# A three-layer graph attention network: the first layer norm kept in PSUM, its two halves transposed apart, and all FFN low halves on VectorE

**Profiler page.** How to read it: one execution, slowest core, us unless ns; L and a number is a source line. 1 busy time by engine, 2 the same in 40 slices (tenths; PEclk the granted TensorE clock), 3 DMA queues, 4 the chain that set the end, 5 groups by cost and what they waited for, 6 DMA issues and landing times.

```text
span 1708.2 us, 34859 instructions
## 1 busy us (share of the span) xinstructions
PE 1560.8 (91%) x10560; PEld 1407.6 (82%) x10560; DVE 1398.3 (82%) x3536; ACT 1218.4 (71%) x2100; POOL 1171.0 (69%) x1570
## 2 busy tenths in 40 slices
PE   3789999999999899999999999989999999999994
PEld 2688888888888888988888898879888888888883
DVE  4778887888888788878888888888888888888862
ACT  4667777877777677767776776767777776777753
POOL 2556776777676666666665665676878778777777
PEclk9899999999999999999999999999999999999997
DMA  6422224223321321121112112212121221212201
GB/s 206 130 93 81 87 76 136 88 75 105 114 79 50 114 85 50 51 99 51 51 65 85 50 51 99 75 50 75 63 99 63 75 75 63 99 63 80 83 26 50
DMA packets 72924, 137.13 MB, mean 80 GB/s; under 512 B 7200, under 2 KB 44960, under 8 KB 72736
## 3 DMA queue, kind: packets, MB, share of 16 engines
q1 hardware_dynamic: 72736, 134.90, 23.1%
HBM read 101.33 MB, written 33.55 MB: 79 GB/s over the span
## 4 chain that ended last, share of the span: by engine, by line
DVE 38%; PE 25%; issue 24%; POOL 6%; ACT 4%; DVEq 1%; DMA 1%; POOLq 0%; ACTq 0%; SPq 0%
PE ps_acc L791 9%; PE ps_hid L726 8%; DVE score L867 6%; DVE hid_lo L945 5%; PE ps_turn L740 5%; DVE h L924 5%; DVE h L929 4%; DVE dot_junk L853 4%; DVE dot_junk L856 3%; POOL h_b L461 3%; DVE y L900 3%; ACT hid_hi L639 2%; DVE stats L909 2%; PE ps_turn L803 2%; DVE mv L913 2%
## 5 line engine op out<-in xcount | busy, mean ns | idle before, releaser
L791 PE MATMUL ps_acc<-w_hi,hid_hi 128*128 128x256 f32 x1536 | 444.2, 289 | 17.5 <-DVE hid_lo L945 17.3
L791 PE MATMUL ps_acc<-w_lo,hid_hi 128*128 128x256 f32 x1536 | 435.7, 284 | 0.0
L791 PE MATMUL ps_acc<-w_hi,hid_lo 128*128 128x256 f32 x1536 | 434.4, 283 | 0.0
L632 ACT ACTIVATE hid<-ps_hid,b_col 128x512 f32<-128x512 f32 x384 | 263.5, 686 | 196.5 <-PE ps_hid L726 196.5
L726 PE MATMUL ps_hid<-ht_hi,w_hi 128*128 128x512 f32 x768 | 316.5, 412 | 0.0
L791 PEld LDWEIGHTS ps_acc<-w_hi,hid_hi 128*128 128x128 f32 x1536 | 291.1, 190 | 23.1 <-DVE hid_lo L945 23.0
L726 PE MATMUL ps_hid<-ht_hi,w_lo 128*128 128x512 f32 x768 | 305.8, 398 | 0.0
L726 PE MATMUL ps_hid<-ht_lo,w_hi 128*128 128x512 f32 x768 | 304.7, 397 | 0.0
L791 PEld LDWEIGHTS ps_acc<-w_hi,hid_lo 128*128 128x128 f32 x1536 | 293.4, 191 | 0.0
L791 PEld LDWEIGHTS ps_acc<-w_lo,hid_hi 128*128 128x128 f32 x1536 | 292.7, 191 | 0.0
L434 POOL TENSOR_TENSOR var<-mv,eps_t 128x2 f32<-128x2 f32 x224 | 69.5, 310 | 321.8 <-DVE mv L913 321.7
(11 more groups left out here) (63 smaller groups left out, 3583.7 us busy)
## 6 DMA issues: line engine op xcount, KB each, us to landing
adj_t<-in_adj SPq DMA_DIRECT2D x16, 1024.0 KB, 6.6
x_mid<-x_new SPq DMA_DIRECT2D x32, 512.0 KB, 3.0
no_edge<-masks SPq DMA_DIRECT2D x32, 512.0 KB, 4.1
x_t<-x_mid SPq DMA_DIRECT2D x32, 512.0 KB, 3.9
x_res<-x_mid SPq DMA_DIRECT2D x32, 512.0 KB, 4.9
x_t<-in_x SPq DMA_DIRECT2D x16, 512.0 KB, 6.2
masks<-no_edge SPq DMA_DIRECT2D x16, 512.0 KB, 2.8
x_res<-in_x SPq DMA_DIRECT2D x16, 512.0 KB, 7.0
```

The source lines that it names most:

```text
L632: nc.scalar.activation(hid[:, k % G_RING, :], ps_hid[k % F1_BANKS][:, :], ACT.Gelu, bias=b1_col[:, u.layer, k:k + 1]).then_inc(hid_set, st ...
L791: mm = nc.tensor.matmul(ps_acc[pair][:, half * D:(half + 1) * D], g[:, k, cols], w[:, k, :], start=(n == 0), stop=(n == len(terms) - 1))
```

**Old kernel.**

| what | value |
| --- | --- |
| median of 3 runs | 1708.08 us (1707.8 to 1710.87) |
| the profiled execution's own time | 1709.94 us |
| its span in the trace | 1708.2 us |
| TensorE (PE) busy | 1560.8 us, 91% of the span |
| VectorE (DVE) busy | 1398.3 us, 82% |
| ScalarE (ACT) busy | 1218.4 us, 71% |
| GpSimd (POOL) busy | 1171.0 us, 69% |
| mean granted TensorE clock | 0.983 of full speed |

**Computes.**

```python
mask = adj + eye(n) > 0
for l in range(3):
    si, sj = x @ attn_w[l, :d], x @ attn_w[l, d:]
    s = si[:, :, None] + sj[:, None, :] + attn_b[l]
    s = where(s >= 0, s, 0.2 * s)
    attn = softmax(where(mask, s, -inf), axis=-1)
    agg = einsum('bij,bjd->bid', attn, x)
    h = layernorm(x + agg, g1[l], beta1[l])
    ff = gelu(h @ W1[l] + b1[l]) @ W2[l] + b2[l]     # 256 -> 1024 -> 256
    x = layernorm(h + ff, g2[l], beta2[l])
out = layernorm(x_in + x)
```

**Modification.** The sum x + agg is no longer written to a tile `y1`: it is written back into its `ps_acc` bank, the moments are read from there, the first of the two affine steps also writes the bank, and only the second writes `h` in SBUF. `feed` therefore waits for `h` of the pair whose bank it takes, not for the sum. On VectorE the affine steps of the first pair move ahead, into the FFN loop behind the third score, and the second pair's sum and moments go ahead of the two `shifts`. On TensorE `turn_h` of the first pair goes ahead of `feed` 2, and the spreading of the scores moves by one FFN row. VectorE makes all eight low halves, and `feed` takes them in order. On ScalarE all four leaky steps go ahead of the four exponentials. Left out below: the constant `POOL_LO`, the tile `y1` and the renamed semaphores.

```diff
@@ -35,7 +35,6 @@
 UNIT = 16
 F1_BANKS = 3
 G_RING = 4
-POOL_LO = (2, 5)
 AGG_AFTER = (2, 3, 7, 7)
...
@@ -231,7 +228,6 @@
         rstd3_set = sem("rstd3_set")
         normed3 = sem("normed3")
 
-        VEC_LO = [k for k in range(FT) if k not in POOL_LO]
         N_PARAMS = 5
 
         def staged(n):
...
@@ -246,6 +242,15 @@
 
             both = adj_t[:, :, :].bitcast(F32).rearrange("p (s h) (g d) -> p s (h g) d", s=2, d=D)
             return both[:, u.parity]
+
+        def acc(t):
+            return ps_acc[t // 2][:, t % 2 * D:(t % 2 + 1) * D]
+
+        def y2_row(t):
+            return y2[:, t, :]
+
+        def x_first_row(u):
+            return lambda t: x_first(u)[:, t, :]
 
         def last(u):
             return u.layer == L - 1
...
@@ -479,14 +484,6 @@
                     pool.wait_ge(x_new_set, u.at + steps(t + 1, NT))
                     tt(x_first(u)[:, t, :], x_new[:, t, :], x_first(u)[:, t, :], ALU.add)\
                         .then_inc(y3_set, steps(1, NT))
-
-            def hidden_lo(u, n):
-                k = POOL_LO[n]
-                if n == 0 and u.has_before():
-                    pool.wait_ge(ff_done, u.at)
-                pool.wait_ge(hid_hi_set, u.at + steps(k + 1, FT))
-                tt(hid_lo[:, k, :], hid[:, k % G_RING, :], hid_hi[:, k, :], ALU.subtract)\
-                    .then_inc(hid_lo_pool, steps(1, len(POOL_LO)))
 
             nc.gpsimd.memset(ident[:, :], 0.0).then_inc(ident_set, 1)
             nc.gpsimd.memset(eye_int[:, :], 0).then_inc(ident_set, 1)
...
@@ -527,13 +524,9 @@
                     scale2(prev, 0)
                     scale2(prev, 1)
                 if u:
-                    hidden_lo(u, 0)
-                if u:
                     add_b2(u)
                 if old and last(old):
                     scale3(old, 1)
-                if u:
-                    hidden_lo(u, 1)
                 if v:
                     rstd_of(v.at, 0, moments1, mv1, var1, rstd1, rstd1_set, 4)
                 if prev:
...
@@ -577,19 +570,18 @@
                 nc.scalar.activation(no_edge[:, :, :], adj_t[:, :, :], ACT.Relu, bias=BIG, scale=-BIG)\
                     .then_inc(masked, UNIT)
 
-            def exps(u, pair):
-
-
-                for t in (2 * pair, 2 * pair + 1):
+            def exps(u):
+
+
+                for t in range(NT):
                     act.wait_ge(scored, u.at + steps(t + 1, NT))
                     nc.scalar.activation(score[:, t, :], score[:, t, :], ACT.Prelu, bias=s_i[:, t:t + 1],
                                          alpha=SLOPE).then_inc(leaked, steps(1, NT))
-                if pair == 0:
-                    act.wait_ge(shifted, u.at + UNIT)
-                    if u.has_before():
-                        act.wait_ge(turned, u.at)
-                        act.wait_ge(recip_set, u.at)
-                for t in (2 * pair, 2 * pair + 1):
+                act.wait_ge(shifted, u.at + UNIT)
+                if u.has_before():
+                    act.wait_ge(turned, u.at)
+                    act.wait_ge(recip_set, u.at)
+                for t in range(NT):
 
                     act.wait_ge(leaked, u.at + steps(t + 1, NT))
                     nc.scalar.activation(prob[:, t, :], score[:, t, :], ACT.Exp, bias=shift[:, t:t + 1],
...
@@ -622,10 +614,7 @@
                     free = k - G_RING
                     back = u.at if free >= 0 else u.at - UNIT
                     free %= FT
-                    if free in POOL_LO:
-                        act.wait_ge(hid_lo_pool, back + steps(POOL_LO.index(free) + 1, len(POOL_LO)))
-                    else:
-                        act.wait_ge(hid_lo_vec, back + steps(free + 1, FT))
+                    act.wait_ge(hid_lo_set, back + steps(free + 1, FT))
                 act.wait_ge(hid_done, u.at + steps(k + 1, FT))
                 if k == 0 and u.is_first():
                     act.wait_ge(b1_in, 16)
...
@@ -694,8 +683,7 @@
                     weight_hi(2 * v.layer)
                 if w:
                     split_x(w)
-                    for pair in range(NP):
-                        exps(w, pair)
+                    exps(w)
                 if w and w.is_first():
                     weight_hi(0)
                 if v:
...
@@ -776,18 +764,15 @@
                     pe.wait_ge(w_lo_set, 2 * u.layer + 2)
                 if half == 0 and next_unit:
 
-                    pe.wait_ge(y1_set, next_unit.at + steps(2 * pair + 2, NT))
+                    pe.wait_ge(h_set, next_unit.at + steps(2 * pair + 2, NT))
                 cols = slice(t * P, (t + 1) * P)
 
-                terms = [(g, w, k) for k in VEC_LO + list(POOL_LO)
+                terms = [(g, w, k) for k in range(FT)
                          for g, w in ((hid_hi, w2_hi), (hid_hi, w2_lo), (hid_lo, w2_hi))]
                 for n, (g, w, k) in enumerate(terms):
                     if t == 0 and n % 3 == 0:
 
-                        if k in POOL_LO:
-                            pe.wait_ge(hid_lo_pool, u.at + steps(POOL_LO.index(k) + 1, len(POOL_LO)))
-                        else:
-                            pe.wait_ge(hid_lo_vec, u.at + steps(k + 1, FT))
+                        pe.wait_ge(hid_lo_set, u.at + steps(k + 1, FT))
                     mm = nc.tensor.matmul(ps_acc[pair][:, half * D:(half + 1) * D], g[:, k, cols], w[:, k, :],
                                           start=(n == 0), stop=(n == len(terms) - 1))
                 if half:
...
@@ -820,14 +805,16 @@
                     for t in range(NT):
                         if v and AGG_AFTER[t] == k:
                             aggregate(v, t)
-                    if w and k == 5:
+                    if w and k == 6:
                         spread_sj(w)
                 if u:
                     feed(u, 0, v)
                     feed(u, 1, v)
+                if v:
+                    turn_h(v, 0)
+                if u:
                     feed(u, 2, v)
                 if v:
-                    turn_h(v, 0)
                     turn_h(v, 1)
                 if u:
                     feed(u, 3, v)
...
@@ -897,16 +884,15 @@
                     dve.wait_ge(x_res_in, u.at + UNIT)
                 for half in range(2):
                     t = 2 * pair + half
-                    v_.scalar_tensor_tensor(out=y1[:, t, :], in0=ps_acc[pair][:, half * D:(half + 1) * D],
-                                            scalar=recip[:, t:t + 1], in1=x_res[:, t, :],
+                    v_.scalar_tensor_tensor(out=acc(t), in0=acc(t), scalar=recip[:, t:t + 1], in1=x_res[:, t, :],
                                             op0=ALU.mult, op1=ALU.add).then_inc(y1_set, steps(1, NT))
 
-            def moments(at, pair, ready, y, stats, mv, signal):
+            def moments(at, pair, ready, row, stats, mv, signal):
 
                 for half in range(2):
                     t = 2 * pair + half
                     dve.wait_ge(ready, at + steps(t + 1, NT))
-                    v_.bn_stats(stats[:, t, :], y[:, t, :]).then_inc(signal, steps(1, 8))
+                    v_.bn_stats(stats[:, t, :], row(t)).then_inc(signal, steps(1, 8))
                 for half in range(2):
                     t = 2 * pair + half
                     dve.wait_ge(signal, at + steps(4 * pair + 1 + half, 8))
...
@@ -921,12 +907,12 @@
                     dve.wait_ge(h_turned, u.at)
                     dve.wait_ge(h_b2_set, u.at)
                 for t in (2 * pair, 2 * pair + 1):
-                    v_.scalar_tensor_tensor(out=h[:, t, :], in0=y1[:, t, :], scalar=mv1[:, t, 0:1],
+                    v_.scalar_tensor_tensor(out=acc(t), in0=acc(t), scalar=mv1[:, t, 0:1],
                                             in1=g1_bc[:, u.layer, :], op0=ALU.subtract, op1=ALU.mult)\
                         .then_inc(centered1, steps(1, NT))
                 for t in (2 * pair, 2 * pair + 1):
                     dve.wait_ge(centered1, u.at + steps(t + 1, NT))
-                    v_.scalar_tensor_tensor(out=h[:, t, :], in0=h[:, t, :], scalar=rstd1[:, t:t + 1],
+                    v_.scalar_tensor_tensor(out=h[:, t, :], in0=acc(t), scalar=rstd1[:, t:t + 1],
                                             in1=beta1_bc[:, u.layer, :], op0=ALU.mult, op1=ALU.add)\
                         .then_inc(h_set, steps(1, NT))
...
@@ -940,10 +926,8 @@
                 if k == 0 and u.has_before():
                     dve.wait_ge(ff_done, u.at)
                 dve.wait_ge(hid_hi_set, u.at + steps(k + 1, FT))
-
-                following = min([j for j in VEC_LO if j > k] + [FT])
                 v_.tensor_tensor(hid_lo[:, k, :], hid[:, k % G_RING, :], hid_hi[:, k, :], ALU.subtract)\
-                    .then_inc(hid_lo_vec, steps(following - k, FT))
+                    .then_inc(hid_lo_set, steps(1, FT))
 
             def residual2(u, pair):
...
@@ -958,46 +942,47 @@
 
             def slot(old, prev, u, v, w):
                 if old and last(old) and not u:
```

(27 more changed lines are left out.)

**Outcome.** Change in run time: +7.9%.

The changed kernel takes 1844.57 us (median of 4 runs, 1838.69 to 1846.43) against 1707.94 us: a ratio of 1.079, with a 95% interval of 1.0763 to 1.0817. It is 136.6 us slower, 12 us above the predicted 1833 us and inside the range of 1770 to 1880 us.

A forecast was written before the change was run, and what follows sets the result against it. TensorE was taken to set the 33.07 us slot, VectorE close behind. A start 3.3 us later, less 0.53 us given back, grows it about 2.8 us; some 47 slots give 130, taken as 125: 1833 us, range 1770 to 1880.

The forecast's parts named there:

- The start of the second FFN matmul: TensorE's start, waiting for first-pair h behind VectorE's third score, low halves and affine steps: 920.8 instead of 917.46, 3.3 us later.
- The price of the affine steps: Four affine steps on VectorE ahead of the second FFN matmul: twice 0.89 = 1.8 us.
- GpSimd's hold on VectorE: GpSimd's low half stops delaying a dot (1.51 us); its b2 additions (3.63 us) start 1.5 us sooner; delay about the same.
- What is given back behind that start: Behind the second FFN matmul's start, the 0.53 us wait for the second transpose of h is saved each slot.

**Why the prediction was right.**

**The main cause.** In nearly every slot TensorE now waits for VectorE to finish `h` of the first pair before its second FFN matmul may take the bank: 3.58 us in one slot where it did not wait at all, 161 us in the execution. It pays again after the wait, since the granted clock then falls from 1.0 to half, for some 3 us in one slot: filling the wait with 26 matmuls that nobody needs brought the kernel from 1844.6 to 1771.3 us, so 73 us of the loss are the clock's. Against both stand about 88 us of older waits that the change removed, which leaves 146 us, near the measured 136.6: those for the transposes of `h` fell from 54.9 to 6.6 us, for the scores' spreading from 39.0 to 12.5, for the low halves from 17.3 to 3.6.

**The start of the second FFN matmul: right.** The prediction held that this start would hang on VectorE, behind the third score, two more low halves and four affine steps, 3.3 us later than before. From the first low half of the slot it is 2.96 us later (16.59 against 13.63 us). The rows of VectorE overlap by some 0.08 us each, so the two low halves moved the third score by 1.17 us and the affine steps took 1.59 us behind it, where the prediction added the full 1.4 and 1.8 us. The price of the affine steps was right: 0.88 and 0.87 us for two, as in SBUF without GpSimd beside them (0.89 and 0.87 us before). That they now read PSUM is what keeps it, for GpSimd's `x_new` runs beside them there: with the sum put back in SBUF and the order kept, the first two took 1.92 us.

**GpSimd's hold on VectorE: right in sum.** The prediction had that delay unchanged: GpSimd's low half would hold up no dot any more, but its additions of b2 would move up beside the dots. Before, beside the dot of 1.51 us (start, duration, operation, count):
```profile
908.65 1.49 POOL L488 TENSOR_TENSOR hid_lo<-hid,hid_hi 128x512 fp32r<-128x512 f32 x1
...
910.36 0.94 DVE L856 CUSTOM_DVE_ANT_0 dot_junk<-x_t,attn_w_bc 128x256 bf16<-128x256 f32 x1
...
911.23 1.20 DVE L945 TENSOR_TENSOR hid_lo<-hid,hid_hi 128x512 fp32r<-128x512 f32 x1
```
After, GpSimd's additions:
```profile
910.44 3.62 POOL L466 TENSOR_TENSOR h_b<-h,b_bc 128x256 f32<-128x256 f32 x4
```
Beside them three dots take 0.95 to 0.96 us each and a low half 1.21 us. Without GpSimd beside them dots take 0.42 to 0.48 us and low halves 0.69 us, so the delay is 2.1 us in a slot before and after. In the changed kernel the two low halves gain nothing on GpSimd: with them put back there it took 1859.2 us, 14.6 us more, and the wait in front of the second FFN matmul was 3.4 us where it is 3.6. The Trainium skill, "SBUF — State Buffer", section "SBUF: two separate sides", says that a VectorE operation with two SBUF inputs and a GpSimd operation that reads SBUF take an exclusive lock on a shared port pair. The traces agree: in the changed kernel with the sum put back in SBUF, affine steps with both tensors in SBUF took 0.88 and 0.93 us each beside GpSimd's `x_new`; in the changed kernel itself those with one in PSUM took 0.44 us beside the same work.

**What is given back behind that start: the wrong term.** The prediction counted 0.53 us a slot for the wait of the second transposes of `h`, and nothing against it. In a slot at full clock the part from that start to the next slot's transposes of the probabilities did become 0.66 us shorter (12.48 against 13.14 us). But in 40 of 46 slots the clock fell and it took 13.85 to 15.06 us, so the stretch from the start to the next slot's first low half grew, by 0.86 us in one slot. The clock was left out of the sum: 73.5 us over 46 slots.

**Why the total came out near all the same.** Two omissions nearly cancel. In the kernel before, the slots at the turn of a layer and those of the last layer had longer waits behind that start (one of 4.34 us twice, and in most slots of the last layer 1.0 us for the second transposes and as much for a low half), and all of them went: about 70 us were saved in this part, not the 25 us that 47 x 0.53 gives. The clock took 73.5 us back. What remains is the part ahead of the start, 138 us over 46 slots; the prediction had 155 us for it (47 x 3.3).

**Which part of the change it is.** Holding the sum in PSUM makes the start depend on `h`: done alone to the kernel before it gives 2047.8 us (one run), with waits of 6 us in the first two layers and 8 us in the last. The new order on VectorE makes `h` of the first pair earlier and cuts that to 3.6 us in the changed kernel (3.4 us with the two low halves back on GpSimd). But the order has a price of its own: with the sum back in SBUF and the new order kept, the kernel still takes 1819.7 us, only 25 us less, for the affine steps then stand ahead of the last low half, and TensorE waits 132 us for that. With the affine steps moved back behind VectorE's FFN loop as well it takes 1762.9 us. The move of the low halves to VectorE alone costs 11 us (1719.4 us). So the bank is the reason for the order, and both lead to the same thing: VectorE, which has almost no idle time in this stretch (0.2 us in one slot), must do the affine steps before TensorE can go through the second FFN matmul.

**What stays open.** The last 43 us, between 1762.9 us and 1719.4 us, lie in what that kernel keeps of the change besides the low halves: TensorE's and ScalarE's new orders and the second pair's sum ahead of the shifts. TensorE's waits for the transposes of `h` are 73.6 us longer there and those for the spreading 52.1 us shorter. Over 46 slots that kernel takes 63 us less ahead of the second FFN matmul than the one with only the low halves moved, and 108 us more from there to the next slot's transposes of the probabilities; so its loss lies behind the start, where the first transposes of `h` now stand one quarter (one node tile's `feed`) earlier. That this order alone makes it is not shown: the orders were not tried apart.

**What to carry to other kernels.**

When a tile stays longer in a PSUM bank, look for the matmul that takes the bank next, and add up what the other engine does before it lets go, from the last instant at which it had idle time. Then put the wait into the sum twice: for its own length, and for what the granted clock does behind it, which rows at either clock show. Less busy time on two engines (here 99 us on VectorE and 176 us on GpSimd) gains nothing when one of them comes later with what a third is waiting for.

**What the runs showed of the hardware.**

The clock's loss behind like waits differs: in the changed kernel, of the slots with waits of 3.57 to 3.63 us some kept the full clock (12.48 us from the second FFN matmul to the next slot's transposes of the probabilities), others took 13.97 or 14.8 us. The trace of before had the same thing in it: behind its two waits of 4.34 us, the second transposes of `h` and the last quarter of the second FFN matmul took 5.63 and 4.75 us, where the slots with waits of 0.5 to 1.3 us have 3.38 us.

VectorE's affine steps that write PSUM cost no more than those that write SBUF (0.44 us for 128x256), and reading the moments' input from PSUM costs the same too (0.75 against 0.74 us for two).
